# Attention's output projection accumulated in PSUM from two parts, with the order of work set anew

### Which function is being tuned?

```python
x = x + 0.5 * _L0_ffn_ref(_layernorm(x), ...)
x = x + _L0_attn_ref(_layernorm(x), ...)      # a Mamba-2 scan
x = x + 0.5 * _L0_ffn_ref(_layernorm(x), ...)
x = x + 0.5 * _L1_ffn_ref(_layernorm(x), ...) # experts, the best 2 of 8
x = x + _L1_attn_ref(_layernorm(x), ...)      # the change is here
x = x + 0.5 * _L1_ffn_ref(_layernorm(x), ...) # experts again

def _L1_attn_ref(x, Wq, bq, Wk, bk, Wv, bv, Wp, bp):
    ...
    q = jax.nn.softmax(q, axis=-1)
    k = jax.nn.softmax(k, axis=-1)
    k_sum = k.sum(axis=-2, keepdims=True)
    D_inv = 1.0 / (q * k_sum).sum(axis=-1, keepdims=True)
    context = jnp.einsum('bhnd,bhnv->bhdv', k, v)
    out = jnp.einsum('bhqd,bhdv->bhqv', q, context)
    out = out * D_inv + q
    out = out.transpose(0, 2, 1, 3).reshape(B, T, C)
    return out @ Wp.T + bp
```

### What does the change do?

Before, GpSimd added the queries to the divided attention rows, `o_o + a_q`, then TensorE transposed the sum and multiplied it by Wp. After, GpSimd's addition is gone. TensorE multiplies the transposed queries `o_qT`, which it has for the numerators already, by Wp and leaves the product in the PSUM bank of `o_proj`; when the divided rows have been transposed, their product with Wp is accumulated on top in the same bank. So each of the eight blocks has four matmuls more and one addition less. The transposition of the rows waits for `o_div` instead of `o_addq`. The bank of `o_proj` is taken earlier, the one taken in its old place (`o_spare`) serves only the filling matmuls, and ScalarE's copy into `o_qT`, which now has a later reader, waits for the `o_proj` of the block before. Constants for the ranks are changed too: GAP, TAP_STEP, three entries of SECOND_AT, and GATED_AGAIN_AT.

```diff
--- before.py
+++ after.py
@@ -79,8 +79,8 @@
 STEP = 25.1
 MAMBA_AT = 32.6
 CHUNK_AT = 29.6
-GAP = 4.9
-TAP_STEP = 0.69
+GAP = 4.92
+TAP_STEP = -0.36
 FOLD_AT = 29.0
 FINISH_AT = 12.7
 AGAIN = 3.26
@@ -90,8 +90,8 @@
 PACE = 3.12
 COMBINED_AT = 13.6
 KV_AT = 137.2
-SECOND_AT = [155.0, 194.0, 199.0, 254.0, 331.0, 308.0, 482.0, 431.0]
-GATED_AGAIN_AT = 48.7
+SECOND_AT = [205.0, 206.0, 199.0, 254.0, 334.0, 308.0, 482.0, 431.0]
+GATED_AGAIN_AT = 48.0
 FIRST = [STEP * b for b in range(NBLK)]
 MAMBA = [t + MAMBA_AT for t in FIRST]
 
@@ -118,7 +118,7 @@
 r_before r_rank r_free r_slot r_expert zero0 zero1 scatter0 scatter1
 sx0 sx1 sx2 sx3 e_tr e_xT e_gu e_silu e_h e_trh e_hT e_down e_y sy0 sy1 sy2 sy3 gather0 gather1 c_add store
 k_var k_rstd k_shift k_xn k_turn k_xT k_qkv k_bias k_sub k_exp k_k k_q k_ctx k_ctxsum k_cm
-o_turn o_qT o_bias o_num o_div o_addq o_turn2 o_oT o_proj o_res
+o_turn o_qT o_bias o_num o_div o_turn2 o_oT o_proj o_res
 dve pool
 """.split()
 
@@ -826,23 +826,29 @@
                                     cm[:, :], start=True, stop=True)
                 last.then_inc(*S.up("o_num"))
                 two.frees("o_div", b + 1)
-                yield T + 7.5, 0.43, ("bank", 1), ("o_addq", b + 1)
+
+                yield T + 2.5, 0.88, ("bank", 1)
+                bank = banks.take(("o_proj", b))
+                on.wait_ge(*bank.freed)
+                for j in T4:
+                    e.matmul(bank.tile[:, j * P:(j + 1) * P], o_qT[:, j * P:(j + 1) * P], p_w[:, :], start=(j == 0), stop=False)
+                bank.freed = ("o_res", b + 1)
+                yield T + 7.5, 0.43, ("bank", 1), ("o_div", b + 1)
                 bank = banks.take(("o_o", b))
                 on.wait_ge(*bank.freed)
                 keep_busy(bank)
-                on.wait_ge("o_addq", b + 1)
+                on.wait_ge("o_div", b + 1)
                 transposes(bank, lambda j: o_o[0][:, j, :]).then_inc(*S.up("o_turn2"))
                 bank.freed = ("o_oT", b + 1)
                 yield T + 9.0, 0.88, ("bank", 1), ("o_oT", b + 1)
-                bank = banks.take(("o_proj", b))
+                bank = banks.take(("o_spare", b))
                 on.wait_ge(*bank.freed)
                 keep_busy(bank)
                 on.wait_ge("o_oT", b + 1)
                 for j in T4:
-                    last = e.matmul(bank.tile[:, j * P:(j + 1) * P], o_oT[0][:, j * P:(j + 1) * P], p_w[:, :],
-                                    start=True, stop=True)
+                    last = e.matmul(banks.tile("o_proj", b)[:, j * P:(j + 1) * P], o_oT[0][:, j * P:(j + 1) * P], p_w[:, :],
+                                    start=False, stop=(j == 3))
                 last.then_inc(*S.up("o_proj"))
-                bank.freed = ("o_res", b + 1)
                 yield None
 
             return ([ffn0(i) for i in range(len(FFN0))] + [mamba(b) for b in range(NBLK)]
@@ -1250,8 +1256,7 @@
                 own(e.tensor_reduce(row(0), qk, AX.X, ALU.max))
                 settled()
                 e.tensor_tensor(qk, qk, wide(row(0)), ALU.subtract).then_inc(*S.up("k_sub"))
-                yield (T + 14.0, 3.6, ("k_exp", b + 1), ("o_addq", b - BLK_PER_BATCH + 1),
-                       ("o_turn", b - BLK_PER_BATCH + 1), ("m_fold", FOLDED_BY[NBLK]))
+                yield (T + 14.0, 3.6, ("k_exp", b + 1), ("o_turn", b - BLK_PER_BATCH + 1), ("m_fold", FOLDED_BY[NBLK]))
                 on.wait_ge("k_exp", b + 1)
                 own(e.tensor_reduce(row(1), qk, AX.X, ALU.add))
                 settled()
@@ -1259,7 +1264,6 @@
                 settled()
                 k_part = grouped(qkv[:, :, DM:2 * DM])
                 e.tensor_tensor(k_part, k_part, wide(row(2)[:, :, AHEADS:]), ALU.mult).then_inc(*S.up("k_k"))
-                on.wait_ge("o_addq", b - BLK_PER_BATCH + 1)
                 on.wait_ge("o_turn", b - BLK_PER_BATCH + 1)
 
                 on.wait_ge("m_fold", FOLDED_BY[NBLK])
@@ -1516,9 +1520,9 @@
 
             def attn_out(b):
                 T, s = SECOND[b], b % 2
-                yield T + 0.7, 0.6, ("o_turn", b + 1), ("o_num", b)
+                yield T + 0.7, 0.6, ("o_turn", b + 1), ("o_proj", b)
                 on.wait_ge("o_turn", b + 1)
-                on.wait_ge("o_num", b)
+                on.wait_ge("o_proj", b)
                 copy(o_qT[:, :], banks.tile("o_q", b)[:, :], "o_qT")
                 yield T + 8.2, 0.6, ("o_turn2", b + 1)
                 on.wait_ge("o_turn2", b + 1)
@@ -1699,9 +1703,6 @@
                 on.wait_ge("k_q", b + 1)
                 on.wait_ge("w_attn", 16)
                 e.tensor_tensor(x, x, p_b[:, :].unsqueeze(1).broadcast_to([P, 4, DM]), ALU.add).then_inc(*S.up("o_bias"))
-                yield T + 6.0, 1.23, ("o_div", b + 1)
-                on.wait_ge("o_div", b + 1)
-                e.tensor_tensor(o_o[0][:, :, :], o_o[0][:, :, :], a_q[b % BLK_PER_BATCH][:, :, :], ALU.add).then_inc(*S.up("o_addq"))
                 yield None
 
             e.memset(neghalf[:, :], -0.5).then_inc(*S.up("const"))
```

### What does the profiler show before the change?

How to read it: one execution, slowest core, us unless ns; L and a number is a source line. 1 busy time by engine, 2 the same in 40 slices (tenths; PEclk the granted TensorE clock), 3 DMA queues, 4 the chain that set the end, 5 groups by cost and what they waited for, 6 DMA issues and landing times.

```text
span 953.8 us, 15824 instructions
## 1 busy us (share of the span) xinstructions
PE 834.4 (87%) x4842; PEld 630.1 (66%) x4842; DVE 623.3 (65%) x2088; ACT 500.5 (52%) x1033; POOL 491.3 (52%) x575
## 2 busy tenths in 40 slices
PE   7999799988899899899988998987999899898950
PEld 7667576756567587676766667746677768666740
DVE  5486687858676875889576767787656583462322
ACT  3875667574866757466455354643555451442310
POOL 4248372758333577745653555278162627434514
PEclk9999999979999999999999999999999999899995
DMA  9200000001001111110222132111222311322411
GB/s 298 119 1 1 0 2 1 1 23 46 0 24 39 37 56 48 50 35 29 72 63 59 51 94 76 34 48 40 58 89 81 96 55 51 107 76 74 121 53 55
DMA packets 69011, 53.92 MB, mean 57 GB/s; under 512 B 7659, under 2 KB 62955, under 8 KB 68715
## 3 DMA queue, kind: packets, MB, share of 16 engines
q1 hardware_dynamic: 60451, 35.45, 12.6%
q0 software_dynamic: 8192, 16.79, 5.9%
q10 hardware_dynamic: 288, 0.67, 0.2%
HBM read 27.32 MB, written 25.56 MB: 55 GB/s over the span
## 4 chain that ended last, share of the span: by engine, by line
PE 42%; POOL 17%; DVE 15%; issue 11%; DMA 8%; ACT 5%; SPq 0%; POOLq 0%; DVEq 0%; ACTq 0%
PE psum L751 9%; POOL c_y L1684 7%; PE psum L492 7%; PE psum L769 5%; POOL sorted_x L1658 5%; DMA c_y<-sorted_y,r_slot 4%; DVE m_cv L982 3%; PE psum L711 2%; DMA sorted_x<-g_xn,r_slot 2%; PE psum L696 2%; PE psum L701 2%; PE psum L640 1%; PE psum L572 1%; DMA e_sx<-sorted_x 1%; PE psum L616 1%
## 5 line engine op out<-in xcount | busy, mean ns | idle before, releaser
L1658 POOL DMA_INDIRECT sorted_x<-g_xn,r_slot x128 | 129.4, 1011 | 109.2 <-DVE r_slot L1180 56.3
L1684 POOL DMA_INDIRECT c_y<-sorted_y,r_slot x128 | 124.9, 975 | 99.5 <-DMA sorted_y<-e_y 39.5
L751 PE MATMUL psum<-gu_w,e_sx 128*128 x368 | 134.7, 489 | 21.8 <-issue 14.7
L751 PEld LDWEIGHTS psum<-gu_w,e_sx 128*128 128x128 f32 x368 | 65.2, 195 | 62.0 <-issue 43.6
L769 PEld LDWEIGHTS psum<-d_w,e_h 88*128 88x128 f32 x736 | 92.2, 191 | 20.2 <-issue 15.7
L769 PE MATMUL psum<-d_w,e_h 88*128 x736 | 99.5, 278 | 4.4 <-ACT e_h L1324 3.7
L1496 ACT ACTIVATE e_h<-psum 128x352 f32<-128x352 f32 x96 | 42.8, 450 | 105.5 <-PE psum L751 105.4
L1199 DVE TENSOR_TENSOR e_h<-e_h,psum 128x352 f32<-128x352 f32 x96 | 47.9, 502 | 68.4 <-ACT e_h L1496 68.1
L1324 ACT ACTIVATE e_h<-psum 88x512 f32<-88x512 f32 x96 | 54.5, 572 | 46.8 <-PE psum L492 46.0
L1217 DVE SCALAR_TENSOR_TENSOR xs<-c_y,r_score,xs 128x128 f32<-128x128 f32 x128 | 41.9, 368 | 55.5 <-DMA c_y<-sorted_y,r_slot 54.2
L487 PE MATMUL psum<-ones 128*128 128x128 f32 x438 | 62.6, 288 | 1.9 <-POOL ones L1709 1.9
(11 more groups left out here) (237 smaller groups left out, 1976.5 us busy)
## 6 DMA issues: line engine op xcount, KB each, us to landing
e_sx<-sorted_x SPq DMA_DIRECT2D x88, 128.0 KB, 2.3
sorted_y<-e_y SPq DMA_DIRECT2D x88, 128.0 KB, 1.9
xs<-in_x SPq DMA_DIRECT2D x8, 256.0 KB, 7.0
sorted_x<-c_y SPq DMA_DIRECT2D x4, 512.0 KB, 14.1
sorted_x<-g_xn,r_slot POOLq DMA_INDIRECT x128, 2.3
c_y<-sorted_y,r_slot POOLq DMA_INDIRECT x128
out<-xs SPq DMA_DIRECT2D x8, 256.0 KB, 2.5
gu_w<-in_gu_w SPq DMA_DIRECT2D x1, 1408.0 KB
```

Source lines behind the costliest of these rows:

```text
L751: last = e.matmul(two.banks[j].tile[:, 0:2 * IEXP], e_xT[k % 4][:, j * P:(j + 1) * P], gu_w[:, bass.ds(which[j] * (2 * IEXP), 2 * IEXP)], ...
L1658: e.indirect_dma_start(out=sorted_x[n], out_offset=bass.IndirectOffsetOnAxis(ap=r_slot[n][:, k, t:t + 1], axis=0), in_=g_xn[i % KEPT][:, j ...
L1684: e.indirect_dma_start(out=c_y[i % 2][:, k, j, :], out_offset=None, in_=sorted_y[n], in_offset=bass.IndirectOffsetOnAxis(ap=r_slot[n][:, k ...
```

### How long did it take before?

| what | value |
|---|---|
| median of 3 runs | 950.49 us (946.0 to 954.17) |
| the profiled execution, its own time | 955.06 us |
| its span in the profile | 953.8 us |
| PE busy | 834.4 us (87%) |
| DVE busy | 623.3 us (65%) |
| ACT busy | 500.5 us (52%) |
| POOL busy | 491.3 us (52%) |
| chain that ended last, by engine | PE 42%, POOL 17%, DVE 15%, issue 11%, DMA 8%, ACT 5% |
| matmuls of ones put in as filling (L487) | x438, 62.6 us within PE's busy time |

### What was predicted before the run?

The prediction took GpSimd's queue to bound the last block's attention output. Gains of 8.2 to 15.8 us, less 2 us for added matmuls, gave 6 to 14; it took 10, so 950.5 - 10 = 940 us, range 928 to 955.

### What happened to the run time?

Change in run time: +0.55%.

The changed kernel took 956.47 us (median of 39 runs, 950.61 to 963.34) against 952.24 us for the kernel before (39 runs, 944.23 to 958.55). The ratio is 1.0055, with a 95% interval of 1.0038 to 1.0073: slower by about half a per cent, where 940 us (928 to 955) had been forecast. The profiled execution of the changed kernel took 958.94 us, its span is 957.6 us.

A forecast was written before the change was run, and what follows sets the result against it.

The forecast's parts named there:

- 12 us for the wait: Last block's attention output: removing the addition and its queue place brings 8.2 to 15.8 us before the matmuls' 2 us charge.
- 2 us for the matmuls: TensorE: four added matmuls a block, 8.8 us in all; most replaces filling or falls into waits, last two blocks charged.
- The addition sat in GpSimd's queue: Last block's attention output: addition started at 812.64 us behind gather issues, though divided rows were finished at 798.2; TensorE idled 5.40 us.
- at least 8.2 us and at most 15.8 us: Before the last block's transposes: 5.40 idle plus 2.84 filling at least; 813.98 - 798.2 at most.
- The matmuls of ones: TensorE shortly before the last block's transposes: 2.84 us of filling, counted with the 5.40 us idle as gain.
- the rule of the low end: TensorE before the last block's transposes: its idle time and filling, 8.2 us, need no other work to be moved.
- The inverse root and the scatters still need GpSimd: Next layernorm and scatters on GpSimd: they still need that engine, so not all 15.8 us can come through.
- The other side: New order leaves last block's root behind the same gathers: no gain, matmuls add 8.8 us, 959 us; slower by over 1%: 0.15.
- The new order was given several us either way: Early stages: reordering can move the time by several us either way.

### Why was the prediction wrong?

The forecast was 940 us (928 to 955), faster; the kernel took 956.47 us, slower by 0.55% (1.0038 to 1.0073).

The main cause is the order of work that the build step computed for the changed computation and constants. It costs 0.67%: two kernels, both without the addition and without the queries' product, one in the old order and one in the new, measured 0.9973 and 1.0040 of the kernel before, 0.67% apart with about 0.4% of error to either side. The banks, the number of filling matmuls and one new wait of ScalarE's copy changed with the order, and no run parts them from it. Leaving the addition out was worth 0.27% (0.9973, interval 0.9944 to 1.0002) and the added matmuls cost 0.15% in the new order, which is not told from nothing. The sum is -0.27 + 0.67 + 0.15 = +0.55%. Against the forecast, which took 12 us for the wait, 2 us for the matmuls and nothing for the order, the wait fell short by 9.4 us and the order added 6.4 us. In the traces, one execution of each kernel, the stretch of TensorE from the first attention output to the experts' last matmuls grew by 5.4 us: 5.8 us more idle time (32.5 to 38.3 us), 10.5 us less filling and 10.0 us more of other matmuls.

Point by point:

- **The addition sat in GpSimd's queue on the path of the last block, and TensorE waited 5.40 us for it.** Read rightly. In the changed kernel the transposes follow the division at once (807.4 + 0.4, then 807.90 us).
- **That wait, with the filling ahead of it, was worth at least 8.2 us and at most 15.8 us.** This is the step that failed. With the addition left out, nothing put in its place and each engine's order kept, the kernel gained 2.6 us. Behind the wait for the addition stood others that ended within a few us of it. With the order kept and the queries' product in place, TensorE passed the transposes 4.8 us earlier and then waited 4.84 us for the expert rows that were next in its order. With the projection also put ahead of those rows, VectorE's residual began only behind sums that had waited 9.33 us for gathers. The chain of waits names the wait that ended last; how much time lies between it and the next one to end, it doesn't say. Here the next one could be read in the old trace as well: right behind the late transposes came those of the expert rows, and VectorE, which had waited 9.66 us for gathered rows, was busy with their sums from 814.85 to 816.15 us, ahead of the residual in its order. So the residual, at 818.54, could move up by 2.4 us and no more, unless the gathers came sooner. Counted from the last block's reciprocal the sums begin after 18.0 us with the addition and without it, and the residual after 21.7 and 21.3 us.
- **The matmuls of ones were counted as time to be won.** They were also misread: the row of 2.84 us is the end of a longer run, cut off by the window of its view. In full it is 102 records from 797.02 to 808.57 us, 11.55 us. From the end of the division at 798.2 us to 813.98 TensorE had nothing but filling and idle time, so by the rule of the low end the whole 15.8 us needed no other work to be moved, and even so nothing like it was gained. The number of filling matmuls is fixed when the program is built. With the addition left out and the order kept, the divided rows were ready at 799.0 us and the transposes still began at 809.22, straight behind the same 102 records: at that block only the 5.4 us behind the filling could come free. No run took the filling out of the old order. That it was not what held the residual shows in the run with the projection put ahead: the projection was done by 810.0 us and the residual began at 814.16, behind the gathered rows.
- **The added matmuls cost 2 us, at most 8.8 us.** In the changed kernel they cost 0.15%, 1.4 us with about 3 us of error, so the term holds there. In the old order one set cost 0.64%, about 6 us, three times the term, and two sets 0.99%. Why they are cheaper in the new order no run shows. Their count was misread: one float32 matmul leaves two records, 64 for the 32 calls, that start 0.11 us apart at full clock, so a block takes 8 x 0.11 = 0.9 us there, near the 1.1 us that four times 0.275 us gave.
- **The inverse root and the scatters still need GpSimd, so not all comes through.** Right, and the loss on the way was greater than priced. In the changed kernel the last residual is 8.1 us earlier, the root behind gathers 1.6 us, the last scatter 2.0 us late.
- **The other side: if the new order leaves the last root behind the same gathers, nothing is gained and the matmuls cost 8.8 us, 959 us.** It named the right direction, and the root does stand behind gathers, but not the reason: the matmuls cost 1.4 us there and not 8.8, and the order cost 6.4 us, so that 959 lies near the measured 956.47 is chance. With the old constants and the new computation the last root was done 26.3 us earlier and the kernel took 975.15 us (1.0246); the last scatter came 17.3 us later, behind other work on the chain. There the early root gained nothing.
- **The new order was given several us either way in the early stages, and nothing in the sum.** It is the largest cost of the change, 0.67%, and in the traces it lies in the late stages: the attention output began no later in the changed kernel (582.1 us) than before (583.5). The new constants are a part of it. Alone, on the old computation, they cost 0.71% (0.33 to 1.09%); on the new one they bring back 1.9%. They are good for one computation and bad for the other.

What stays open: which of the displaced stages carries the 0.67%. The three waits on VectorE, 12.6 us in sum, appear in the changed kernel and in the same kernel without the queries' product, and not in the kernel before nor in the one in the old order with neither the addition nor the product, but no run undid one of them alone.

### What carries over to other kernels?

Before a wait is counted as gain, look for the second wait behind it: what stands next in the same engine's order, and when did its data come? The gain is the distance to that, not the length of the wait. Look also at what the build put ahead of the wait to fill it, and read it over its whole length: it stays when the wait goes. In a kernel whose order comes from a model, a local change is two changes, the work and a new order; keep the order fixed (let the model go on counting the removed stage) and each can be timed alone, and constants fitted to one computation are not to be carried to another.

### What did the runs show of the hardware?

The clock at which the last projection ran depended on what TensorE had done before. Granted clock in the windows view (window, length, PE, PEld, DVE, ACT, POOL busy (x), PEclk, DMA share, GB/s), first around the wait for expert rows in the kernel with the old order, without the addition and with the queries' product:

```profile
797.00:809.00 12.00, 12.00 (x110) 12.00 (x109) 3.19 (x10) 0.60 (x1) 9.03 (x10) 1.00 0.17 51
809.00:813.00 4.00, 0.81 (x8) 0.58 (x6) 0.00 (x0) 0.60 (x1) 3.08 (x4) 1.00 0.15 49
...
816.00:819.00 3.00, 2.66 (x13) 2.45 (x13) 1.26 (x4) 1.15 (x3) 1.89 (x2) 0.50 0.19 50
```

then the same kernel with the projection put ahead of that wait:

```profile
806.00:810.00 4.00, 3.21 (x27) 2.81 (x26) 0.00 (x0) 0.60 (x1) 2.97 (x3) 1.00 0.17 49
```

In the first TensorE was filled to 809 us, then busy for only 0.81 us of the next four, and the projection ran at a granted clock of 0.50, the 1.2 GHz level: 16 records from 817.36 to 820.77, 0.213 us each. In the second it ran at 1.00, the 2.4 GHz level: the records start 0.112 us apart from 808.26 to 809.60. So the same matmuls cost nearly twice as much behind the wait. The Trainium skill's page TensorE: Matmul & The Clock Gate, Part 1 (the HAM clock gate), says that the array's clock is gated to half rate after idleness and released by activity; the factor of 1.9 here agrees. The slow clock did not go away with the projection moved: it fell on the experts' gate-up matmuls behind the wait, which ran at 0.50 from 815 to 819 us.

Equal instructions in equal order do not start at equal times: the four kernels that keep the old order issue the same instructions in the same order as the kernel before up to the first reciprocal of the attention output. It began between 581.1 us (the projection put ahead) and 590.5 us (the queries' product twice, in an execution of 968.58 us against a median of 960.42), 583.5 us in the kernel before. Positions late in two traces are better compared from a common event than from the start.
